# Regrouped TensorE passes in sort, attention scores and the last layer of a graph network kernel

## The chip, the cores and the metric

The kernel runs on one core of one Trainium2 chip. The time is the device time of one execution in microseconds; the kernel before was run three times. A core has five engines with a queue of instructions each: TensorE (PE in the profile, with its weight loads as PEld), VectorE (DVE), ScalarE (ACT), GpSimd (POOL) and SyncE (SP, which issues DMAs). They meet only at semaphores.

## The reference, cut to what matters

Four graph layers on 100000 nodes of 128 features and 50000 edges (sorted by dst), each with a residual and a layer norm:

```python
x = layernorm(x + gat(x, ...))            # 4 heads: score = h[src].a_src + h[dst].a_dst, softmax over src
x = layernorm(x + attention(x, Wq, Wk, Wv, Wo))   # e = Q[dst] . K[src]
x = layernorm(x + gcn(gcn(x)))
# last layer, per edge
h = silu(emb(edge_weight) @ mlp_w0 + mlp_b0)      # emb: 8 values, 64 wide
h = silu(h @ mlp_w1 + mlp_b1)
w = h @ mlp_w2 + mlp_b2                           # 128 wide: the radial weights
msg = products of w, x[src] @ W_up and the edge's direction   # 2 x 128 wide
x = layernorm(x + segment_sum(msg, dst) @ W_out)  # W_out: 256 x 128
```

## The kernel before

Edges are padded to 392 chunks of 128; an item is four chunks (512 edges), and there are 98 items. The program is a list of stages (`prepare`, `scores_and_sort`, `gat_softmax`, `gat_sums`, `first_layer`, `attention_scores`, `attention_softmax`, `second_layer`, `gcn_first`, `gcn_second`, `final_edges`) with a barrier of all engines after each.

Inside a stage each engine runs its own program, written as `pipeline(engine, (part, lag), ...)`: in slot q it runs its parts in the order listed, each on item q minus its lag. There is no planner; the order on an engine is this order, and an engine waits at each semaphore wait before it goes on. Buffers come in twos or fours (`[u % 2]`, `[u]`), and `wait_item(engine, sems, t, u, back)` waits until the item `back` before has freed the buffer.

`prepare` (line 201) loads the weights. ScalarE's queue issues them one after another (lines 298 to 333) and then computes a square root (335) for which VectorE waits (377).

`scores_and_sort` (line 451) does three things at once. GpSimd gathers, per item, the rows of `x` by dst and by src (514, 516), 8 indirect DMAs; before item q it waits until the buffer of item q-4 is stored (`xd_stored`) and turned (`turned`). TensorE turns both (735, 737) and multiplies them with the attention vectors (744, 745), ScalarE copies between (767, 768, 773), SP stores the gathered rows and the scores (795, 799). VectorE meanwhile sorts 65536 keys in SBUF; for some exchanges it needs TensorE to transpose its tiles (`flip`, 758). TensorE's program therefore runs its pipeline up to the slot in `TURN_SLOTS` (line 65), waits for `records_ready`, does the turn, and goes on: twenty turns, the last before slots 27, 27, 29 and 31. SP's program stops at slot 27 (`SORTED_SLOT`) for the sorted records. Then VectorE and ScalarE norm the nodes from slot 32 on (shift, statistics, scale, at 716, 1309 and 1352).

`attention_scores` (line 1440): GpSimd gathers rows by src (1472, 4 per item), SP loads the rows by dst (1483), TensorE turns these (1502) and multiplies with `wqk` (1509), VectorE takes the dot products (1566) and releases the gather buffer (`kept`). Beside this the radial network runs on the same items: first layer (1515, one product per chunk against `m0g`, 64 of 128 output rows used), silu on ScalarE (1547), second layer (1521), silu (1552), bias row and third layer (1527, 1529), a copy by ScalarE (1557), a store by SP (1487).

`final_edges` (line 1951): GpSimd gathers rows (2006) and scatters finished rows to the output (1998), in one program: gather of item q, then scatter of item q - `SCATTER_LAG`. ScalarE scales (2052), TensorE turns (2019), projects (2026), VectorE makes the messages of 2 x 128 columns (2075 to 2082), TensorE turns both halves (2034), VectorE scans both over the edges (2090), TensorE multiplies with `wout` in two parts (2042), VectorE adds the node and takes statistics (2097, 1309), ScalarE norms (1332, 1352).

## Time and profile before

| what | us |
|---|---|
| median of 3 runs | 5685.92 |
| the three runs | 5683.26, 5685.92, 5690.93 |
| profiled execution, whole | 5683.35 |
| its span from first to last instruction | 5681.4 |
| busy: PE, DVE, ACT, POOL | 3539.0, 3560.6, 2624.0, 3662.2 |
| mean granted TensorE clock | 0.764 |

The profile is of one execution. A group by line gives the busy time and the mean of one instruction and, behind the second bar, the idle time of that engine just before these instructions and what ended it; "issue" means that the engine waited for nothing that the profile shows.
### The profile page before, as it was taken

Reading aid. Unit: us, or ns where it says so; the run is one execution under the profiler, and the core shown is the slowest. Engines: PE = TensorE matmul, PEld = TensorE weight load, DVE = VectorE, ACT = ScalarE, POOL = GpSimd, SP = SyncE. Lnnn points to the kernel's source line nnn. Section 1 sums busy time; section 2 is a strip of 40 time slices with the busy share of each in tenths; the row PEclk is TensorE's granted clock in tenths of the full one; section 3 lists DMA queues with packets and bytes.
Section 4 is the critical chain, followed back from the end, with each engine's and each line's share of the span. In section 5 each row is a group of like instructions: output and inputs, shape, how many; then the busy total and the mean of one; then the engine's idle time right before and its main releaser. Section 6 shows DMA issues by size and latency. Waiting matters only on the chain. (4 is left out here: it accounts for less than half of the span.)

```text
span 5681.4 us, 83670 instructions
## 1 busy us (share of the span) xinstructions
PE 3539.0 (62%) x18822; PEld 2882.0 (51%) x18822; DVE 3560.6 (63%) x12705; ACT 2624.0 (46%) x6767; POOL 3662.2 (64%) x3928
## 2 busy tenths in 40 slices
PE   3546555499728881554999555455578866556654
PEld 2535555466415550444877444454555546555654
DVE  6587555466555554887222499644467768777776
ACT  0105666488628881555444244322245553333333
POOL 4767777677737772333777433477767767777777
PEclk9855555599869995777999777688767768787777
DMA  2327777588717774444888577566668764333332
GB/s 64 78 62 238 243 241 240 171 253 263 210 51 220 214 225 119 121 130 126 210 211 212 154 201 199 153 161 161 156 179 207 205 165 112 98 98 95 98 98 77
DMA packets 1287275, 925.52 MB, mean 163 GB/s; under 512 B 163260, under 2 KB 1174241, under 8 KB 1286899
## 3 DMA queue, kind: packets, MB, share of 16 engines
q1 hardware_dynamic: 1170800, 743.88, 45.7%
q0 software_dynamic: 112896, 179.36, 13.9%
q10 hardware_dynamic: 3458, 1.02, 0.1%
q14 instruction: 88, 0.72, 0.0%
q8 instruction: 33, 0.54, 0.0%
HBM read 506.86 MB, written 422.54 MB: 164 GB/s over the span
## 5 line engine op out<-in xcount | busy, mean ns | idle before, releaser
L994 POOL DMA_INDIRECT t_alpha<-gsm_raw,gsm_edge_idx x392 | 379.7, 969 | 197.0 <-issue 119.2
L194 PE MATMUL gs_tp<-kept_ident,gs_xs 128*128 128x128 f32 x784 | 271.2, 364 | 330.5 <-DMA gs_xs<-t_t,kept_idx_b 233.0
L2006 POOL DMA_INDIRECT mss_xs<-t_x,kept_idx_a x392 | 378.3, 965 | 147.3 <-issue 118.5
L514 POOL DMA_INDIRECT sort_xd<-in_x_dram,kept_dst_idx x392 | 376.8, 961 | 144.2 <-issue 117.9
L1998 POOL DMA_INDIRECT out_dram<-mss_o,kept_scat_idx x392 | 391.9, 1000 | 119.3 <-issue 118.7
L1865 POOL DMA_INDIRECT gs_xs<-t_z,kept_idx_a x392 | 381.8, 974 | 135.0 <-issue 119.2
L987 POOL DMA_INDIRECT gsm_raw<-t_al,gsm_from_idx x392 | 370.4, 945 | 142.0 <-issue 119.2
L516 POOL DMA_INDIRECT sort_xs<-in_x_dram,kept_src_idx x392 | 381.1, 972 | 119.5 <-issue 119.5
L1472 POOL DMA_INDIRECT asc_xs<-t_t,kept_idx_a x392 | 370.0, 944 | 136.0 <-issue 109.7
L1768 POOL DMA_INDIRECT gs_xs<-t_t,kept_idx_b x392 | 370.0, 944 | 128.2 <-issue 119.2
L2052 ACT ACTIVATE mss_xk<-mss_xs 128x128 f32<-128x128 f32 x392 | 125.1, 389 | 585.2 <-DMA mss_xs<-t_x,kept_idx_a 585.2
L1391 POOL TENSOR_TENSOR l_xb<-l_x,kept_bias 128x512 f32<-128x512 f32 x98 | 128.4, 1312 | 366.3 <-DMA l_x<-t_xdst 365.6
L2090 DVE TENSOR_TENSOR_SCAN mss_sc<-kept_cont,mss_sc,mss_tp 128x512 f32<-128x512 f32 (+1 forms) x196 | 240.2, 1267 | 183.2 <-PE mss_tp L2034 181.4
L1352 ACT ACTIVATE gsm_o<-gsm_y,gsm_nb,gsm_rs 128x128 f32<-128x128 f32 x784 | 323.5, 489 | 15.4 <-issue 15.1
L2019 PE MATMUL mss_xtp<-kept_ident,mss_xk 128*128 128x128 f32 x392 | 89.6, 372 | 384.3 <-ACT mss_xsT L2058 360.3
L194 PEld LDWEIGHTS gs_tp<-kept_ident,gs_xs 128*128 128x128 f32 x784 | 145.5, 186 | 359.1 <-DMA gs_xs<-t_t,kept_idx_b 204.9
L2042 PE MATMUL mss_op<-kept_wout,mss_sc 128*128 128x128 f32 x1568 | 309.2, 380 | 23.8 <-DVE mss_y L2097 23.7
L1566 DVE CUSTOM_DVE_ANT_0 asc_prod<-asc_qp,asc_xs 128x128 f32<-128x128 f32 x392 | 90.7, 287 | 368.7 <-DMA asc_xs<-t_t,kept_idx_a 347.1
L2042 PEld LDWEIGHTS mss_op<-kept_wout,mss_sc 128*128 128x128 f32 x1568 | 300.9, 295 | 26.7 <-issue 21.8
L1352 ACT ACTIVATE sort_o<-sort_x,sort_nb,sort_rs 128x128 f32<-128x128 f32 x792 | 312.0, 486 | 0.6 <-DMA t_t<-sort_o 0.6
L1809 ACT ACTIVATE gs_o<-gs_y,kept_dlastB 128x128 f32<-128x128 f32 x392 | 125.1, 390 | 381.1 <-DVE gs_y L1827 381.1
L1820 DVE TENSOR_TENSOR_SCAN gs_sc<-kept_cont,gs_sc,gs_tp 128x512 f32<-128x512 f32 (+1 forms) x98 | 125.4, 1280 | 273.1 <-PE gs_tp L195 272.1
(530 smaller groups left out, 11738.9 us busy)
## 6 DMA issues: line engine op xcount, KB each, us to landing
t_t<-sort_o SPq DMA_DIRECT2D x66, 792.0 KB
t_x<-gsm_o SPq DMA_DIRECT2D x196, 264.0 KB
sort_x<-in_x_dram SPq DMA_DIRECT2D x66, 768.0 KB
gsm_x<-t_t SPq DMA_DIRECT2D x196, 256.0 KB
t_z<-gsm_z SPq DMA_DIRECT2D x196, 256.0 KB
out_dram<-gsm_o SPq DMA_DIRECT2D x196, 256.0 KB
t_t<-l_o SPq DMA_DIRECT2D x98, 264.0 KB, 3.1
t_t<-ats_o SPq DMA_DIRECT2D x98, 264.0 KB, 3.9
```

The costliest lines, as they stand in the source:

```text
L194: pe.matmul(out, lhsT=a, rhs=ident[:], start=True, stop=False, is_transpose=True)
L514: pool.indirect_dma_start(xd[u][:, j, :], None, A["x"], bass.IndirectOffsetOnAxis(K["dst_idx"][:, c:c + 1], 0)).then_inc(gathered[u], 16)
L516: pool.indirect_dma_start(xs[u][:, j, :], None, A["x"], bass.IndirectOffsetOnAxis(K["src_idx"][:, c:c + 1], 0)).then_inc(gathered[u], 16)
L987: pool.indirect_dma_start(raw[:, c, 0:HEADS], None, T["al"], bass.IndirectOffsetOnAxis(from_idx[:, c:c + 1], 0)).then_inc(gathered[u], 16)
L994: pool.indirect_dma_start(T["alpha"], bass.IndirectOffsetOnAxis(edge_idx[:, c:c + 1], 0), raw[:, c, :], None).then_inc(scattered[u], 16)
L1352: ac = act.activation(norm["o"][u][:, g, :], norm["y"][u][:, g, :], ACT.Identity, bias=norm["nb"][u][:, g:g + 1], scale=norm["rs"][u][:, g ...
L1472: pool.indirect_dma_start(xs[u][:, j, :], None, T["t12"][0:EP + N], bass.IndirectOffsetOnAxis(K["idx_a"][:, c:c + 1], 0)).then_inc(gathere ...
L1768: pool.indirect_dma_start(xs[u][:, j, :], None, T["t12"], bass.IndirectOffsetOnAxis(K["idx_b"][:, c:c + 1], 0)).then_inc(gathered[u], 16)
L1865: pool.indirect_dma_start(xs[u][:, j, :], None, T["z1"], bass.IndirectOffsetOnAxis(K["idx_a"][:, c:c + 1], 0)).then_inc(gathered[u], 16)
L1998: pool.indirect_dma_start(T["out"], bass.IndirectOffsetOnAxis(K["scat_idx"][:, c:c + 1], 0), o[u][:, j, :], None, bounds_check=N - 1, oob_ ...
L2006: pool.indirect_dma_start(xs[u][:, j, :], None, T["x3"], bass.IndirectOffsetOnAxis(K["idx_a"][:, c:c + 1], 0)).then_inc(gathered[u], 16)
L2042: mm = pe.matmul(op[u % 2][:, j, :], sc[u][:, a, j * P:(j + 1) * P], K["wout"][:, a, :], start=(a == 0), stop=(a == parts - 1))
```

## The change

In sort the scores of an item are made from the turned side: two products with the attention vectors as weights and 512 edges as columns, giving a line of 4 rows, which ScalarE copies and TensorE turns back with four transposes. The turned tiles have two PSUM buffers each, lags grow, and SP stores scores five slots late in place of one. In attention scores the radial network takes two chunks at a time, one in rows 0 to 63 and one in rows 64 to 127: `m1` holds the second layer's weights twice on its diagonal, `m2` the third layer's in two halves side by side; the bias is added by VectorE, which takes over ScalarE's copy. In the last layer the messages are multiplied with `wout` ahead of the scan (they are turned, copied by ScalarE, reduced from 256 to 128 rows), scanned once, and turned back. `prepare` loads the doubled weights.

The core of the diff, context left out:

```diff
-SCATTER_LAG = 13
+SCATTER_LAG = 15
...
-    act.dma_start(K["m0"][0:NB, 0:64], A["L3_gnn_mlp_w0"]).then_inc(small_loaded, 16)
-    act.dma_start(K["m1"][0:64, 0:64], A["L3_gnn_mlp_w1"]).then_inc(small_loaded, 16)
-    act.dma_start(K["m2"][0:64, :], A["L3_gnn_mlp_w2"]).then_inc(small_loaded, 16)
-    act.dma_start(K["mb0"][0:64, :], A["L3_gnn_mlp_b0"].rearrange("(c a) -> c a", a=1)).then_inc(small_loaded, 16)
-    act.dma_start(K["mb1"][0:64, :], A["L3_gnn_mlp_b1"].rearrange("(c a) -> c a", a=1)).then_inc(small_loaded, 16)
+    for half in range(2):
+        rows_of = slice(64 * half, 64 * half + 64)
+        act.dma_start(K["m1"][rows_of, rows_of], A["L3_gnn_mlp_w1"]).then_inc(small_loaded, 16)
+        act.dma_start(K["m2"][rows_of, half, :], A["L3_gnn_mlp_w2"]).then_inc(small_loaded, 16)
+        act.dma_start(K["mb0"][rows_of, :], A["L3_gnn_mlp_b0"].rearrange("(c a) -> c a", a=1)).then_inc(small_loaded, 16)
+        act.dma_start(K["mb1"][rows_of, :], A["L3_gnn_mlp_b1"].rearrange("(c a) -> c a", a=1)).then_inc(small_loaded, 16)
...
-    dve.memset(K["m0"][:], 0.0)
-    dve.memset(K["mb0"][:], 0.0)
-    link(dve.memset(K["mb1"][:], 0.0))
...
-    link(dve.tensor_copy(shift[:], K["bias0"][:]))
+        dve.memset(sline[v][:], 0.0).then_inc(o_zeroed, 1)
...
+    link(dve.tensor_copy(shift, K["bias0"][:]))
     def shift_x(t, u):
-        dve.tensor_tensor(x[u][:], x[u][:], shift[:].unsqueeze(1).broadcast_to([P, WIDE, D]), ALU.add).then_inc(x_used[u], 1)
+        dve.tensor_tensor(x[u][:], x[u][:], shift.unsqueeze(1).broadcast_to([P, WIDE, D]), ALU.add).then_inc(x_used[u], 1)
...
     def turn(t, u):
-        wait_item(pe, copied, t, u, 1, 2)
-        for j in range(4):
-            pe.transpose(tpd[:, j, :], xd[u][:, j, :], K["ident"][:])
-        for j in range(4):
-            tr = pe.transpose(tps[:, j, :], xs[u][:, j, :], K["ident"][:])
+        wait_item(pe, copied, t, u, 2, 2)
+        for j in range(4):
+            pe.transpose(tpd[u % 2][:, j, :], xd[u][:, j, :], K["ident"][:])
+        for j in range(4):
+            tr = pe.transpose(tps[u % 2][:, j, :], xs[u][:, j, :], K["ident"][:])
     def score(t, u):
+        wait_item(pe, line_ready, t, u, 1)
+        pe.matmul(lp[0:HEADS, :], K["wa"][:, HEADS:8], xdT[u % 2][:].rearrange("p j i -> p (j i)"), start=True, stop=False)
+        pe.matmul(lp[0:HEADS, :], K["wa"][:, 0:HEADS], xsT[u % 2][:].rearrange("p j i -> p (j i)"), start=False, stop=True).then_inc(summed[u], 1)
+    def turn_line(t, u):
+        pe.wait_ge(line_ready[u], t + 1)
-            pe.matmul(sps[:, j, 0:HEADS], xdT[u % 2][:, j, :], K["wa"][:, HEADS:8], start=True, stop=False)
-            mm = pe.matmul(sps[:, j, 0:HEADS], xsT[u % 2][:, j, :], K["wa"][:, 0:HEADS], start=False, stop=True)
-        mm.then_inc(scored[u], 1)
-    parts = [(score, 1), (turn, 0)]
+            tr = pe.transpose(sps[:, j, :], sline[u % 2][:, j * P:(j + 1) * P], K["ident"][:])
+        tr.then_inc(scored[u], 1)
+    parts = [(turn_line, 3), (score, 2), (turn, 0)]
...
     def copy(t, u):
+        wait_item(act, summed, t, u, 2)
+        act.copy(xdT[u % 2][:], tpd[u % 2][:]).then_inc(copied[u], 1)
+        act.copy(xsT[u % 2][:], tps[u % 2][:]).then_inc(copied[u], 1)
+    def take_line(t, u):
+        act.wait_ge(summed[u], t + 1)
-        act.copy(xdT[u % 2][:], tpd[:]).then_inc(copied[u], 1)
-        act.copy(xsT[u % 2][:], tps[:]).then_inc(copied[u], 1)
+        act.copy(sline[u % 2][0:HEADS, :], lp[0:HEADS, :]).then_inc(line_ready[u], 1)
...
-    act.wait_ge(o_zeroed, 2)
+    act.wait_ge(o_zeroed, 4)
-             (take, 1), (copy, 0))
+             (take, 4), (take_line, 2), (copy, 1))
...
-    parts = [(store_o, BEFORE + 2, WIDES), (load_x, BEFORE - 2, WIDES), (store_al, 1), (store_xd, 0)]
+    parts = [(store_o, BEFORE + 2, WIDES), (load_x, BEFORE - 2, WIDES), (store_al, 5), (store_xd, 0)]
...
     def turn(t, u):
-        wait_item(pe, copied, t, u, 1)
-        for j in range(4):
-            tr = pe.transpose(tp[:, j, :], xd[u][:, j, :], K["ident"][:])
+        wait_item(pe, copied, t, u, 2)
+        for j in range(4):
+            tr = pe.transpose(tp[u % 2][:, j, :], xd[u][:, j, :], K["ident"][:])
...
     def first(t, u):
-        for j in range(4):
-            mm = pe.matmul(hp1[:, j, :], K["m0g"][:, (4 * u + j) % 8, :], radial_block(K, t, u), start=True, stop=True)
+        for pair in range(2):
+            mm = pe.matmul(hp1[:, pair, :], K["m0g"][:, 2 * (u % 2) + pair, :], radial_block(K, t, u), start=True, stop=True)
     def second(t, u):
-        pe.matmul(hp2[:].rearrange("p j i -> p (j i)"), K["m1"][:], h1[u % 2][:].rearrange("p j i -> p (j i)"),
+        pe.matmul(hp2[:, 0:2, :].rearrange("p j i -> p (j i)"), K["m1"][:], h1[u % 2][:].rearrange("p j i -> p (j i)"),
     def third(t, u):
-        pe.matmul(wp[:], K["row0"][:], K["mb2"][:].unsqueeze(1).broadcast_to([P, 4, D]), start=True, stop=False)
-        for j in range(4):
-            mm = pe.matmul(wp[:, j, :], h2[u % 2][:, j, :], K["m2"][:], start=False, stop=(j == 3))
+        for pair in range(2):
+            mm = pe.matmul(wp[:, 2 * pair:2 * pair + 2, :], h2[u % 2][:, pair, :], K["m2"][:], start=True, stop=True)
-    pipeline(pe, (third, 2), (second, 1), (multiply, 1), (first, 0), (turn, 0))
+    pipeline(pe, (third, 2), (second, 1), (multiply, 2), (first, 0), (turn, 0))
...
     def copy(t, u):
-        act.copy(xdT[u % 2][:], tp[:]).then_inc(copied[u], 1)
+        act.copy(xdT[u % 2][:], tp[u % 2][:]).then_inc(copied[u], 1)
     def first(t, u):
-        act.activation(h1[u % 2][:], hp1[:], ACT.Silu, bias=K["mb0"][:, 0:1]).then_inc(h1_done[u], 1)
+        act.activation(h1[u % 2][:], hp1[:, 0:2, :], ACT.Silu, bias=K["mb0"][:, 0:1]).then_inc(h1_done[u], 1)
     def second(t, u):
-        act.activation(h2[u % 2][:], hp2[:], ACT.Silu, bias=K["mb1"][:, 0:1]).then_inc(h2_done[u], 1)
-    def keep(t, u):
-        act.wait_ge(wp_ready[u], t + 1)
-        wait_item(act, w_stored, t, u, 4, 16)
-        act.copy(w[u][:], wp[:]).then_inc(w_ready[u], 1)
-    pipeline(act, (keep, 2), (second, 1), (first, 0), (copy, 0))
+        act.activation(h2[u % 2][:], hp2[:, 0:2, :], ACT.Silu, bias=K["mb1"][:, 0:1]).then_inc(h2_done[u], 1)
+    pipeline(act, (second, 1), (first, 0), (copy, 1))
...
-    pipeline(dve, (dot, 2))
+    def keep(t, u):
+        dve.wait_ge(wp_ready[u], t + 1)
+        wait_item(dve, w_stored, t, u, 4, 16)
+        dve.tensor_tensor(w[u][:], wp[:], K["mb2"][:].unsqueeze(1).broadcast_to([P, 4, D]), ALU.add).then_inc(w_ready[u], 1)
+    pipeline(dve, (keep, 2), (dot, 2))
...
     def load_y(t, u):
-    pipeline(sp, (load, 0), (load_y, 5))
+    pipeline(sp, (load, 0), (load_y, 7))
...
     def turn_sums(t, u):
-        wait_item(pe, scanned, t, u, 1)
+        wait_item(pe, msg_copied, t, u, 1)
     def reduce(t, u):
+        pe.wait_ge(msg_copied[u], t + 1)
+        wait_item(pe, scanned, t, u, 1)
+        for a in range(parts):
+            mm = pe.matmul(rp[:], K["wout"][:, a, :], mT[u % 2][:, a, :], start=(a == 0), stop=(a == parts - 1))
+        mm.then_inc(reduced_t[u], 1)
+    def turn_back(t, u):
-            for a in range(parts):
-                mm = pe.matmul(op[u % 2][:, j, :], sc[u][:, a, j * P:(j + 1) * P], K["wout"][:, a, :], start=(a == 0), stop=(a == parts - 1))
-        mm.then_inc(reduced[u], 1)
-    pipeline(pe, (turn_x, 1), (reduce, 7), (project, 3), (turn_sums, 5))
+            tr = pe.transpose(op[u % 2][:, j, :], sc[u][:, j * P:(j + 1) * P], K["ident"][:])
+        tr.then_inc(reduced[u], 1)
+    pipeline(pe, (turn_x, 1), (turn_back, 9), (project, 3), (reduce, 7), (turn_sums, 5))
...
-    pipeline(act, (copy_x, 2), (lambda t, u: norm_root(norm, act, t, u), 9), (scale_x, 0),
-             (lambda t, u: norm_apply(norm, act, t, u, scattered, 64), 10))
+    def copy_msg(t, u):
+        act.wait_ge(sums_turned[u], t + 1)
+        wait_item(act, reduced_t, t, u, 2)
+        for a in range(parts):
+            ac = act.copy(mT[u % 2][:, a, :], tp[:, a].rearrange("p j i -> p (j i)"))
+        ac.then_inc(msg_copied[u], 1)
+    pipeline(act, (copy_x, 2), (copy_msg, 6), (lambda t, u: norm_root(norm, act, t, u), 11), (scale_x, 0),
+             (lambda t, u: norm_apply(norm, act, t, u, scattered, 64), 12))
...
     def scan(t, u):
-        dve.wait_ge(sums_turned[u], t + 1)
+        dve.wait_ge(reduced_t[u], t + 1)
-        for a in range(parts):
-            sn = dve.tensor_tensor_scan(sc[u][:, a, :], goes_on(K, t, u), tp[:, a].rearrange("p j i -> p (j i)"),
-                                        sc[(u - 1) % BUFS][:, a, 4 * P - 1:4 * P], ALU.mult, ALU.add)
-        sn.then_inc(scanned[u], 1)
+        dve.tensor_tensor_scan(sc[u][:], goes_on(K, t, u), rp[:], sc[(u - 1) % BUFS][:, 4 * P - 1:4 * P],
+                               ALU.mult, ALU.add).then_inc(scanned[u], 1)
...
-    pipeline(dve, (scan, 6), (messages, 4), (combine, 8), (lambda t, u: norm_scale(norm, dve, t, u), 9))
+    pipeline(dve, (scan, 8), (messages, 4), (combine, 10), (lambda t, u: norm_scale(norm, dve, t, u), 11))
```

## Rows read from the trace of the kernel before

**Rows 1.** windows of three stretches: length, then busy us per engine (instructions), clock, DMA share, GB/s

```profile
380.00:700.00 320.00, 183.10 (x803) 167.99 (x803) 213.35 (x701) 170.16 (x469) 224.23 (x234) 0.50 0.69 212
2692.00:3182.00 490.00, 481.11 (x3136) 381.32 (x3136) 117.61 (x970) 239.68 (x393) 369.97 (x392) 0.99 0.83 210
...
4663.00:5673.00 1010.00, 580.83 (x3528) 556.15 (x3528) 744.17 (x2157) 343.67 (x980) 770.21 (x784) 0.78 0.37 97
```

**Rows 2.** groups by line, GpSimd: count, busy us, mean ns, idle us before and releasers

```profile
L1998 POOL DMA_INDIRECT out_dram<-mss_o,kept_scat_idx x392 | 391.9, 1000 | 119.3 <-issue 118.7 <-DMA out_dram<-mss_o,kept_scat_idx 0.3 <-ACT mss_o L1352 0.3
...
L516 POOL DMA_INDIRECT sort_xs<-in_x_dram,kept_src_idx x392 | 381.1, 972 | 119.5 <-issue 119.5
...
L2006 POOL DMA_INDIRECT mss_xs<-t_x,kept_idx_a x392 | 378.3, 965 | 147.3 <-issue 118.5 <-POOLq L93 28.1 <-ACT mss_o L1352 0.6
L514 POOL DMA_INDIRECT sort_xd<-in_x_dram,kept_dst_idx x392 | 376.8, 961 | 144.2 <-issue 117.9 <-DMA t_xdst<-sort_xd 26.0 <-PE sort_tps L737 0.3
...
L1472 POOL DMA_INDIRECT asc_xs<-t_t,kept_idx_a x392 | 370.0, 944 | 136.0 <-issue 109.7 <-POOLq L93 16.8 <-DMA t_xsrc<-asc_xs 9.4
```

**Rows 3.** timeline of sort: start us, length us, engine, line, [idle before, releaser]

```profile
397.14 0.94 POOL L514 DMA_INDIRECT sort_xd<-in_x_dram,kept_dst_idx  x1 [12.64 <-DMA t_xdst<-sort_xd]
...
429.61 1.02 POOL L514 DMA_INDIRECT sort_xd<-in_x_dram,kept_dst_idx  x1 [10.67 <-DMA t_xdst<-sort_xd]
...
442.38 1.97 PE L758 MATMUL sort_flip<-kept_ident,sort_merged 128*128 128x128 f32 x8 [9.28 <-DVEq L645]
...
448.20 0.51 SPq L795 DMA_DIRECT2D t_xdst<-sort_xd  x1
...
453.46 0.94 POOL L514 DMA_INDIRECT sort_xd<-in_x_dram,kept_dst_idx  x1 [2.36 <-DMA t_xdst<-sort_xd]
```

**Rows 4.** timeline of preparation's queue on ScalarE and of one memset in gat_sums

```profile
21.21 0.35 ACTq L319 DMA_DIRECT2D kept_m<-in_L_gnn_mlp_w_dram  x1
21.59 0.51 ACTq L320 DMA_DIRECT2D kept_m<-in_L_gnn_mlp_w_dram  x1
...
22.77 0.62 ACTq L322 DMA_DIRECT2D kept_mb<-in_L_gnn_mlp_b_dram  x1
...
30.70 0.43 DVE L378 TENSOR_SCALAR prep_rnorm<-prep_rnorm 128x512 f32<-128x512 f32 x1 [11.33 <-ACT prep_rnorm L335]
...
2195.09 0.91 DVE L1233 MEMSET kept_m0g<- 128x1024 f32 x1 [0.28 <-DVE kept_emb L1232]
```

**Rows 5.** timeline of sort, TensorE, scores and first turns of one item

```profile
427.71 0.59 PE L744 MATMUL sort_sps<-kept_wa,sort_xdT 128*128 128x4 f32 x2 [1.16 <-ACT sort_xsT L768]
...
431.15 1.09 PE L735 MATMUL sort_tpd<-kept_ident,sort_xd 128*128 128x128 f32 x4
432.04 1.06 PE L737 MATMUL sort_tps<-kept_ident,sort_xs 128*128 128x128 f32 x4
```

**Rows 6.** timeline of attention scores, TensorE, one item

```profile
2899.42 1.02 PE L1527 MATMUL asc_wp<-kept_mb,kept_row 128*128 128x512 f32 x2
2900.28 1.05 PE L1529 MATMUL asc_wp<-kept_m,asc_h 128*128 128x128 f32 x8
2901.17 1.02 PE L1521 MATMUL asc_hp<-asc_h,kept_m 128*128 128x512 f32 x2
...
2904.25 1.02 PE L1527 MATMUL asc_wp<-kept_mb,kept_row 128*128 128x512 f32 x2
```

**Rows 7.** groups by line of the last stage's window, VectorE

```profile
L2090 DVE TENSOR_TENSOR_SCAN mss_sc<-kept_cont,mss_sc,mss_tp 128x512 f32<-128x512 f32 (+1 forms) x196 | 240.2, 1267 | 183.2 <-PE mss_tp L2034 181.4 <-issue 1.7
...
L2097 DVE TENSOR_TENSOR mss_y<-mss_y,mss_op 128x512 f32<-128x512 f32 x98 | 66.6, 680 | 0.0
```

**Rows 8.** timeline of the last stage's end, ScalarE and GpSimd

```profile
5652.02 3.18 ACT L1352 ACTIVATE mss_o<-mss_y,mss_nb,mss_rs 128x128 f32<-128x128 f32 x8
...
5671.24 0.99 POOL L1998 DMA_INDIRECT out_dram<-mss_o,kept_scat_idx  x1 [0.31 <-issue]
```

**Rows 9.** windows, gcn_second

```profile
4134.00:4663.00 529.00, 423.32 (x1764) 290.13 (x1764) 377.32 (x1376) 280.69 (x882) 381.78 (x392) 0.70 0.77 196
```

More of the change, by code:

```diff
@@ L335, in _ @@
             nc.scalar.activation(rnorm[:], sq[:, :, 0], ACT.Sqrt).then_inc(norm_ready, 1)
-        N_SMALL = 2 * HEADS + 5 + 1 + 8 + 1
+        N_SMALL = 2 * HEADS + 8 + 1 + 8 + 1
         @block.vector
@@ L471, in scores_and_sort @@
         diff = sb("diff", [P, SORTF // 2])
-        tpd, tps = ps("tpd", [P, 4, P]), ps("tps", [P, 4, P])
+        sline = [sb(f"sline{v}", [P, 4 * P]) for v in range(2)]
+        tpd, tps = [ps(f"tpd{v}", [P, 4, P]) for v in range(2)], [ps(f"tps{v}", [P, 4, P]) for v in range(2)]
+        lp = ps("lp", [P, 4 * P])
         sps = ps("sps", [P, 4, P])
-        shift = ps("shift", [P, D])
         dst_ints = sb("dst_ints", [P, SORTF], I32)
@@ L493, in scores_and_sort @@
         flip = ps("flip", [P, 2, SORTF])
+        shift = flip[:, 0, 0:D]
+        summed, line_ready = sems("summed"), sems("line_ready")
         gathered, xd_stored, turned, copied = sems("gathered"), sems("xd_stored"), sems("turned"), sems("copied")
@@ L1449, in attention_scores @@
         rows = sb("rows", [P, 4, P])
-        h1 = [sb(f"h1{v}", [P, 4, P]) for v in range(2)]
-        h2 = [sb(f"h2{v}", [P, 4, P]) for v in range(2)]
+        h1 = [sb(f"h1{v}", [P, 2, P]) for v in range(2)]
+        h2 = [sb(f"h2{v}", [P, 2, P]) for v in range(2)]
         w = [sb(f"w{u}", [P, 4, D]) for u in range(BUFS)]
-        tp = ps("tp", [P, 4, P])
+        tp = [ps(f"tp{v}", [P, 4, P]) for v in range(2)]
         qp = [ps(f"qp{v}", [P, 4, D]) for v in range(2)]
@@ L1963, in final_edges @@
         o = [sb(f"o{u}", [P, 4, D]) for u in range(BUFS)]
-        sc = [sb(f"sc{u}", [P, parts, 4 * P]) for u in range(BUFS)]
+        sc = [sb(f"sc{u}", [P, 4 * P]) for u in range(BUFS)]
+        mT = [sb(f"mT{v}", [P, parts, 4 * P]) for v in range(2)]
         msg = [sb(f"msg{v}", [P, 4, 2 * D]) for v in range(2)]
@@ L1972, in final_edges @@
         xtp = ps("xtp", [P, 4, P])
+        rp = ps("rp", [P, 4 * P])
         up = [ps(f"up{v}", [P, 4, D]) for v in range(2)]
@@ L1976, in final_edges @@
         msg_ready, msg_chain, sums_turned, scanned = sems("msg_ready"), sems("msg_chain"), sems("sums_turned"), sems("scanned")
+        msg_copied, reduced_t = sems("msg_copied"), sems("reduced_t")
         reduced, combined, scattered, zero_set = sems("reduced"), sems("combined"), sems("scattered"), sem("zero_set")
@@ L2149, in kept @@
     K["bias0"], K["b0"], K["b1"], K["mb2"] = [sb(n, for_weights) for n in ("bias0", "b0", "b1", "mb2")]
-    K["m0"], K["m1"], K["m2"] = [sb(n, for_weights) for n in ("m0", "m1", "m2")]
+    K["m1"], K["m2"] = sb("m1", for_weights), sb("m2", [P, 2, D])
     K["row0"] = sb("row0", [P, P])
@@ L2175, in build @@
                 sb_radial = stage_makers(nc, radial, "kept")[0]
-                K["m0g"] = sb_radial("m0g", [P, 8, P])
+                K["m0g"] = sb_radial("m0g", [P, 4, P])
                 K["emb"] = sb_radial("emb", [P, EIGHTS * P])
```

2 lines of the change are left out of this document (1 added, 1 removed).

## The prediction

> **What bounds the kernel now.** I read the windows first, then the groups by line, then the timeline around the waits. The work is a row of stages with a barrier between them, so each touched stage has to be read by itself. In attention scores TensorE is busy 481 of 490 us and looks like the bound [rows 1]. It is not. In all three stages GpSimd issues the row gathers and scatters, one indirect DMA per 128 rows, and the column of idle time in the groups by line says "issue" for almost all of it: about 0.30 us per instruction in which GpSimd waited for nobody [rows 2]. Summed, busy and idle: sort 376.8 + 144.2 + 381.1 + 119.5 = 1021.6 us for 784 issues; attention scores 370.0 + 136.0 = 506.0, of which 16.8 is the stage's start, so 489.2 for 392; last stage 378.3 + 147.3 + 391.9 + 119.3 = 1036.8, of which 28.1 is the start, so 1008.7 for 784. Those three sums are 2519.6 us and are, within a few us of start and end, the three stages. GpSimd is therefore the clock of all three: 10.0 us per item in sort (8 gathers of 1.25), 4.99 in attention scores (4), 10.2 in the last stage (4 gathers, 4 scatters). An item is 512 edges and there are 98. The only time in which GpSimd waited for others is 26.0 us in sort [rows 2], and nearly all of it is three waits of 12.64, 10.67 and 2.36 us [rows 3]. What the change takes from TensorE, VectorE or ScalarE elsewhere lies beside GpSimd's issue.
>
> **The change part by part.**
>
> *Preparation.* ScalarE's queue issued m0, m1, m2, mb0, mb1; it will issue m1, m2, mb0, mb1 twice and no m0. VectorE waits 11.33 us for the square root that stands behind these issues on that queue [rows 4], so they are on the path. Added: m1 and m2 again, 22.77 - 21.59 = 1.18 us, and two biases at 0.62 and a gap of 0.03 (as 21.59 - 21.21 - 0.35) each, 1.30; removed: m0, 21.59 - 21.21 = 0.38. Net +2.1. The memsets ahead (one matrix fewer, one twice as wide, two small ones and a chained wait fewer) give back about 0.2. Taken: +1.9 us; bounds +1.5 and +2.3.
>
> *Table of the first radial weights.* It halves, and its memset with it: 0.91 us on VectorE, followed without a gap by the stage's chain [rows 4]. -0.45 us; not less than -0.5, not over 0 if the loads come later.
>
> *Sort, the waits of GpSimd.* TensorE runs its slots in program order with the sort's turns between them. When it stands at a turn, waiting for VectorE's sort, no later item is turned or scored. Gather q needs the xd buffer of item q-4 both stored and turned. Before, SP's store of xd in slot q stood behind the store of the scores of item q-1, and these came from TensorE behind the turn: after the flip that starts at 442.38 come eight score pairs, then SP issues the xd store at 448.20, and its landing releases GpSimd at 453.46 [rows 3]. Afterwards the score store is for item q-5, long ready, so the xd store goes as soon as the gather has landed. What is late next is the turn itself, still behind the flip. Its time at this clock: the 16 small score passes take 431.15 - 427.71 = 3.44 us and the 8 turns 432.04 + 1.06 - 431.15 = 1.95 [rows 5]. The new score is 2 matmuls of 512 columns in two passes each. These are 2048 columns, as many as the 16 passes of 128 columns had on the weight side; in attention scores 512 columns in two passes take 2900.28 - 2899.42 = 0.86 us at full clock and 8 passes of 128 columns 2901.17 - 2900.28 = 0.89 [rows 6], so the score costs the same 3.44. The four added turns of the line cost half of 1.95 less the pipeline's end, 0.89. Flips end at 444.1, and 0.9 + 3.4 + 1.9 = 6.2 us later, at 450.4, item 31 is turned and gather 35 may start, at 450.5 instead of 453.46: -3.0 us. GpSimd is there by then, because the wait before it, ended at 429.61, shortens by the same exchange by 1 to 2 us (without that it arrives at 451.1, which leaves -2.4). Bounds: at full clock the 6.2 becomes 3.1, GpSimd itself becomes the later one, and the gain is about -6; if the line's turns push TensorE behind VectorE's sort (in the densest place, two slots in a row, it had a margin of about one us), the sort's chain is later and the gain is gone: 0. Taken -3.0, for the row that it starts from has the low clock [rows 1].
>
> *Sort, elsewhere.* Per item ScalarE gets a copy of the line and TensorE one us; both sit in 10 us. The moved copy of the shift joins VectorE's chain (an estimate, 0.3 us) behind the last flip. At the end the last item's scores come one copy and one set of turns later (about +1.5 us), but the last norm item of ScalarE, which stood between the copies and the score's copy, has gone ahead. Taken 0; bounds -1.5 and +1.5.
>
> *Attention scores.* TensorE before, per item: bias row, four products, second layer, q, first layer, turn: 2904.25 - 2899.42 = 4.83 us [rows 6], just under GpSimd's 4.99. After: third layer 2 x 256 columns in two passes, 0.86; second 0.43; q 0.89; first 0.45; turn 0.44 (four passes of 128 columns each): 3.07 us. Saved 1.76 us x 98 = 172 us of TensorE, all beside GpSimd: 0. VectorE takes the add that replaces ScalarE's copy, about 0.68 us by the nearest add of this shape [rows 7], in a stage in which it is busy 118 of 490 us [rows 1]. The new wait: VectorE's add stands before the dot in its slot, so the dot of an item, and behind it the release of GpSimd's buffer, now wait for the third layer; that layer waits for the add of the item before. At full clock this ring has several us of room in 5, and four gather buffers cover some 10 more. Taken 0; bounds -1 (start and end) and the first rival's price.
>
> *Last stage.* One scan instead of two: VectorE -1.27 x 98 = -120 us (half of 240.2) [rows 7] of 1010, TensorE four turns more, ScalarE two copies (1.2 us) per item in 10.2. GpSimd waited for them 0.3 to 0.6 us in all [rows 2]. The chain from gather to scatter is two slots longer and the scatter lag two items longer. The number of GpSimd's issues is the same, so the stage is unless a scatter comes too early. At the end, the last item's rows were normed at 5652.02 + 3.18 = 5655.2 and their scatters are the last four, up to 5671.24 [rows 8], beginning three issues of 1.29 us earlier at 5667.4: 12 us of room, and the last gather will be issued 8 x 1.29 = 10.3 us sooner, against two slots more. A slot is an estimate: the last gather was issued 14 items of scatters, 56 x 1.29 = 72 us, before the end, at 5600, and the ten slots from there to 5655 took 5.5 us each; two are 11, so 12 us of room stay 11. Taken 0; bounds -2 and +5.
> Is there anything in that -2? GpSimd's issues here are longer (means 965 and 1000 ns) than in attention scores (944), whose VectorE works from PSUM [rows 2]. If that came from VectorE's busy time as such, 392 x (21 + 16) ns = 14 us of excess (16 over the usual 984 of a scatter, an estimate) would shrink with 120/744 of VectorE's work, by 2 us. The Trainium skill, SBUF — State Buffer, section Who interferes with whom, says instead that a VectorE instruction with at most one SBUF input outside the two-port modes does not contend with GpSimd; the scan reads one side from PSUM and the messages' products stay, so by the page this is 0. The rows alone leave 0 to -2.
>
> **Sum.** +1.9 - 0.45 - 3.0 + 0 + 0 + 0 = -1.6 us. The profiled execution took 5683.35 us for a span of 5681.4 (1.95 around it), and lies 2.6 under the median of 5685.92, inside the spread of 7.7. Against it: 5681.8; as a median: 5684.3.
>
> **The rivals.**
> *First: slower, by TensorE's clock in attention scores.* Before, TensorE leaves no gaps and is granted 0.99; after, it is busy 3.07 of 4.99 us at full clock and will idle in each item. In sort, with 183 of 320 us busy, it was granted 0.50 throughout, in gcn second with 423 of 529 only 0.70 [rows 1, 9]. At the low level the item takes 3584 columns (third 1024, second 512, q 1024, first 512, turn 512) x 1.68 ns (3.44 us for 2048 [rows 5]) = 6.0 us, more than GpSimd's 4.99; 98 x 1.0 = +99 us if it stayed there. It decides from the point where over two thirds of the stage is at the low level, (4.99 - 3.07)/(6.0 - 3.07) = 0.66, a mean clock under 0.67, or where one low stretch is so long that the buffers' 10 us are used up, about ten items. Against it: at the low level TensorE would have no gap left here, while in sort it had gaps at the low level, and gcn second is still granted 0.70. A tenth of the full effect already leaves the 0.2%.
> The Trainium skill, TensorE: Matmul & The Clock Gate, section HAM oscillation, speaks against the change here: bursts of matmuls shorter than the waits between them are throttled again and again and each starts slow. By that rule it would be this rival; the rows of gcn second [rows 9] agree that the clock oscillates, not that it holds a saturated engine down.
> *Second: slower, by late scatters.* If the longer chain is late at the start of the last stage (first scatter 64 gathers x 1.25 = 80 us after the first gather, chain 12 slots of 5 us plus VectorE's and TensorE's backlog) or at its end, GpSimd waits once, +3 to +12 us: total near 5692.
> *Third: faster, all waits of sort go.* If the turns caught up too, 26 us: 5660. Against it: gather q still needs item q-4 turned behind the flip.
> *Fourth: faster in proportion to TensorE's time in attention scores*, where it is the busiest engine: 172 us less, 5514. This would need TensorE to be what GpSimd waits for; its idle column says otherwise.
>
> **Chances.** Forecast 0.76; first rival 0.10 (of it 0.03 too small to see); second 0.07 (half of it within 0.2%); third and fourth and any other gain together 0.07. A measurement of this kernel tells some 0.2%, 11 us, from no change. Faster 0.07, same 0.81, slower 0.12. Range 5676 to 5698: the forecast with the bounds (-6 to +5), the spread of medians, and the second rival.
>
> **What would show it.** GpSimd's five groups have the same counts and means, and its waits for others in sort fall from 26.0 to 20 to 24 us, ended by the turn and not by the xd store. The square root in preparation 2 us later. Attention scores still about 490 us with TensorE busy far less and granted 0.7 to 0.9, GpSimd's idle still "issue". Last stage still 1009 us from first to last issue. I am wrong if GpSimd waits in attention scores for the dot (first rival), if an issue itself gets longer or shorter, or if sort's end moves by more than 6 us.

## The result: 5788.0 us, 102 us slower, all of it in a stage that was forecast at -3

The kernel after takes 5787.97 us (median of 8 runs, 5786.33 to 5789.44); the kernel before, run beside it, 5685.67 (8 runs, 5683.26 to 5690.93). The ratio is 1.0178, with a 95% interval of 1.0167 to 1.0190. The profiled spans are 5785.2 and 5681.4 us, 103.8 apart. The forecast was 5684.3 in a range of 5676 to 5698, with 0.12 for slower: wrong in sign and size, and the cause is none of the four rivals.

The first thing to read is where the difference starts. Start of each stage's first GpSimd work, in us:

| stage | before | after | difference |
|---|---|---|---|
| sort, first gather | 61.0 | 62.6 | +1.6 |
| gat_softmax, first gather | 1105.1 | 1208.6 | +103.5 |
| attention scores | 2692.5 | 2795.8 | +103.3 |
| gcn_first | 3629.5 | 3734.7 | +105.2 |
| last stage | 4663.6 | 4768.1 | +104.5 |
| end | 5681.4 | 5785.2 | +103.8 |

Preparation costs 1.6, sort 102, everything behind it within 2 us of nothing. The two stages in which most TensorE and VectorE work was saved moved by nothing.

The groups of GpSimd in the kernel after, beside [rows 2]:

```profile
L2013 POOL DMA_INDIRECT out_dram<-mss_o,kept_scat_idx x392 | 392.2, 1001 | 119.3 <-issue 117.8 <-ACT mss_o L1364 0.9 <-DMA out_dram<-mss_o,kept_scat_idx 0.6
...
L517 POOL DMA_INDIRECT sort_xs<-in_x_dram,kept_src_idx x392 | 379.5, 968 | 127.7 <-issue 127.4 <-PE sort_tps L739 0.3
L515 POOL DMA_INDIRECT sort_xd<-in_x_dram,kept_dst_idx x392 | 378.5, 966 | 200.3 <-PE sort_tps L739 100.2 <-issue 100.1
L2021 POOL DMA_INDIRECT mss_xs<-t_x,kept_idx_a x392 | 376.6, 961 | 146.0 <-issue 119.1 <-POOLq L93 26.8
```

An issue costs what it did before. But GpSimd now waits 100.2 us for TensorE's turns in sort, where it waited 26.0 for three stores. From the first gather to the end of the last, sort takes 1085.7 us in place of 1021.3: +64.4. From the last gather to the next stage's first gather it is 60.3 us in place of 22.8: +37.4. With the 1.6 of preparation these are 103.4 of the 103.8. (Not all of the longer wait is added time: the column "issue" of the same two groups falls from 237.4 to 227.5.)

The windows of the same stretches (columns as in [rows 1]) for the kernel after: the first is sort's 380 to 700, the second sort with norms throughout, then attention scores and the last stage.

```profile
380.00:700.00 320.00, 148.97 (x457) 60.50 (x458) 187.19 (x597) 153.54 (x418) 209.21 (x218) 0.69 0.67 181
700.00:1000.00 300.00, 150.56 (x435) 58.24 (x436) 149.28 (x597) 178.07 (x486) 203.99 (x217) 0.69 0.77 215
2795.00:3285.00 490.00, 358.67 (x2156) 315.76 (x2156) 181.31 (x1068) 140.69 (x295) 370.01 (x392) 0.93 0.82 210
4768.00:5776.00 1008.00, 579.13 (x2744) 434.14 (x2744) 629.35 (x2059) 438.51 (x1176) 768.82 (x784) 0.82 0.37 98
```

In the second window no engine is near full: TensorE is busy 151 of 300 us, ScalarE 178, VectorE 149, GpSimd 204. Yet the stage is slow. That is what a ring looks like: engines that wait for each other in turn. The timeline of TensorE and ScalarE shows it, one slot of sort in the kernel after:

```profile
810.33 0.14 ACT L785 COPY sort_al<-sort_sps 128x16 f32<-128x16 f32 x1
...
810.61 1.09 PE L752 MATMUL sort_sps<-kept_ident,sort_sline 128*128 128x128 f32 x4 [5.06 <-ACT sort_al L785]
...
811.63 1.87 PE L745 MATMUL sort_lp<-sort_xdT,kept_wa 128*4 128x512 f32 x2
...
813.30 1.91 PE L746 MATMUL sort_lp<-sort_xsT,kept_wa 128*4 128x512 f32 x2
815.14 0.80 PE L737 MATMUL sort_tpd<-kept_ident,sort_xd 128*128 128x128 f32 x4
...
815.25 0.58 ACT L780 COPY sort_sline<-sort_lp 4x512 f32<-4x512 f32 x1 [4.78 <-PE sort_lp L746]
...
816.21 0.57 ACT L775 COPY sort_xsT<-sort_tps 128x512 f32<-128x512 f32 x1
816.68 4.72 ACT L1364 ACTIVATE sort_o<-sort_x,sort_nb,sort_rs 128x128 f32<-128x128 f32 x12
821.31 0.29 ACT L790 ACTIVATE sort_sd<-sort_mv,kept_quarter_eps 128x12 f32<-128x12 f32 x1
...
821.70 0.14 ACT L785 COPY sort_al<-sort_sps 128x16 f32<-128x16 f32 x1
...
821.99 1.08 PE L752 MATMUL sort_sps<-kept_ident,sort_sline 128*128 128x128 f32 x4 [5.61 <-ACT sort_al L785]
```

The reader is to see two brackets: TensorE's `turn_line` waited 5.06 us for ScalarE's `take`, and ScalarE's `take_line` waited 4.78 us for TensorE's scores. While one works, the other stands. In slot q TensorE runs turn_line(q-3), score(q-2), turn(q); ScalarE runs norm, roots, take(q-4), take_line(q-2), copy(q-1). There is one buffer `sps`, so turn_line(q-3) waits until take(q-4) has read it, and take(q-4) stands in ScalarE's slot q, the same slot, behind the norm. And take_line(q-2) waits for score(q-2) of TensorE's slot q, which stands behind turn_line. The period is the whole round: turn of the line and scores 4.64 (810.61 to 815.25), three copies 1.43 (to 816.68), norm 4.63 (to 821.31), roots 0.39, take and the way back 0.29: 11.38 us. GpSimd asks for 10.0. The slot shown is one of the longer ones: between 500 and 1080 us the takes stand 10.6 to 11.4 us apart, 11.1 in the mean.

Now the tail. GpSimd is only as far ahead as its four buffers let it be, and once its last gather has landed the ring still has slots of 11 us to run: the take and the turn it releases stand at 1153.9, 1165.3, 1176.7 and 1187.3. Before, the last items went through at the pace of their arrival. Not all of the +37.4 is the ring's: with the ring open the same stretch still takes 26.3 us; the experiment on the scores' store, below, says why.

### The profile page after: what moved, and what is told of

Read it like the earlier page. It is cut to its first block and busy times, and to the rows that moved or that the text cites. A ratio compares the mean times of both kernels' runs of the same rounds, so it can differ in the third digit from the quotient of the medians.

```text
span 5785.2 us, 79244 instructions
## 1 busy us (share of the span) xinstructions
PE 3405.3 (59%) x16274; PEld 2420.3 (42%) x16274; DVE 3507.0 (61%) x12704; ACT 2661.1 (46%) x6963; POOL 3664.5 (63%) x3928
## 5 line engine op out<-in xcount | busy, mean ns | idle before, releaser
L515 POOL DMA_INDIRECT sort_xd<-in_x_dram,kept_dst_idx x392 | 378.5, 966 | 200.3 <-PE sort_tps L739 100.2
L2013 POOL DMA_INDIRECT out_dram<-mss_o,kept_scat_idx x392 | 392.2, 1001 | 119.3 <-issue 117.8
L780 ACT COPY sort_sline<-sort_lp 4x512 f32<-4x512 f32 x98 | 56.4, 575 | 626.3 <-PE sort_lp L746 626.3
L752 PE MATMUL sort_sps<-kept_ident,sort_sline 128*128 128x128 f32 x392 | 100.1, 407 | 380.2 <-ACT sort_al L785 380.1
L2116 DVE TENSOR_TENSOR_SCAN mss_sc<-kept_cont,mss_sc,mss_rp 128x512 f32<-128x512 f32 (+1 forms) x98 | 125.5, 1280 | 261.0 <-PE mss_rp L2056 260.6
L1164 PEld LDWEIGHTS gsm_hp<-kept_w,gsm_zT 128*128 128x128 f32 x1568 | 221.0, 204 | 101.8 <-issue 101.8
```

What stands on the lines that cost most here:

```text
L515: pool.indirect_dma_start(xd[u][:, j, :], None, A["x"], bass.IndirectOffsetOnAxis(K["dst_idx"][:, c:c + 1], 0)).then_inc(gathered[u], 16)
L1164: mm = pe.matmul(hp[u % 2][:, j, :], zT[u % 2][:, j, :], K["w1"][:], start=False, stop=(j == 3))
L2013: pool.indirect_dma_start(T["out"], bass.IndirectOffsetOnAxis(K["scat_idx"][:, c:c + 1], 0), o[u][:, j, :], None, bounds_check=N - 1, oob_ ...
```

## The experiments

Theory R: the ring above, which exists because of where `take` stands (one slot's lag), is the whole loss. Theory W: the added passes and the copy are too much work beside the norm. The first four kernels ran together; the kernel before took 5682.99 there (19 runs, 5675.89 to 5693.17).

**One number in the kernel after**, which opens the ring and takes no work away:

```diff
-    (take, 4), (take_line, 2), (copy, 1))
+    (take, 3), (take_line, 2), (copy, 1))
```

> Theory R (a ring of waits): in sort, TensorE's slot begins with the turns of the score line, which wait for ScalarE's take of the item before (al_ready); with a lag of 4 that take stands in ScalarE's same slot, behind 12 norm instructions (4.7 us) and two roots, and ScalarE's next line copy waits for TensorE's scores. The two engines then run one after the other, 11.1 us a slot against GpSimd's 10.0. With a lag of 3 the take is one slot earlier and the work is the same. R expects the slot back at 10.0 us, no wait of GpSimd for the turns after the last flip, and 5680 to 5690 us in all. Theory W (load): the line copy, four more turns and long score passes fill the slot of TensorE and ScalarE; the lag changes nothing, 5780 to 5795 us.

Measured: 5684.7 us (10 runs, 5680.05 to 5691.18), ratio to before 1.0002 (0.9992 to 1.0012). All of the loss is gone with all of the work still there. Its timeline, the same instructions, from the profile of its slowest run. TensorE's turn of the line, which needs the take of the item before, now finds it done in ScalarE's slot before and goes straight on from the turns; the take of the same item then waits 0.93 us for it:

```profile
787.93 1.06 PE L739 MATMUL sort_tps<-kept_ident,sort_xs 128*128 128x128 f32 x4
...
788.75 0.29 ACT L792 ACTIVATE sort_sd<-sort_mv,kept_eps 128x12 f32<-128x12 f32 x1
788.79 1.06 PE L752 MATMUL sort_sps<-kept_ident,sort_sline 128*128 128x128 f32 x4
...
789.97 0.17 ACT L785 COPY sort_al<-sort_sps 128x16 f32<-128x16 f32 x1 [0.93 <-PE sort_sps L752]
...
797.74 1.11 PE L737 MATMUL sort_tpd<-kept_ident,sort_xd 128*128 128x128 f32 x4 [5.54 <-DMA sort_xs<-in_x_dram,kept_src_idx]
```

The long wait of TensorE is now for the gathered rows: GpSimd sets the pace again, with 10.0 us an item. The window of the same 300 us shows more items done than in the kernel after:

```profile
700.00:1000.00 300.00, 157.75 (x481) 80.04 (x479) 168.13 (x660) 202.95 (x539) 226.82 (x241) 0.72 0.82 238
```

**The lag stays 4, but the take goes first in ScalarE's slot**, ahead of the norm (`pipeline(act, (take, 4), (norm ...), (root ...), (take_line, 2), (copy, 1))`):

> The lag of the take stays 4, but it is put first in ScalarE's slot, ahead of the norm of 12. R: the ring loses the norm and the roots (5.3 us) and is 6 us long, the slot is 10.0 us again, 5680 to 5695 us. W: as the changed kernel, 5780 to 5795 us.

Measured: 5688.18 us (one run), GpSimd's waits for TensorE 22.4 us in sort. So it is not the lag as such. With the take first, the norm and the roots run beside TensorE's part of the round and not ahead of it, and the ring is short enough.

**A ring put into the kernel before**, with no pass or copy added:

```diff
-    (take, 1), (copy, 0))
+    (take, 2), (copy, 0))
...
-    (store_al, 1), (store_xd, 0)]
+    (store_al, 2), (store_xd, 0)]
```

> The kernel before, with no work added: only the lag of ScalarE's take goes from 1 to 2 (and SP's store of the scores with it), so that TensorE's scores wait for a take in ScalarE's same slot. R: a ring of scores 3.4 and turns 1.95 (low clock), two copies 1.1, norm 4.7, roots 0.5, take 0.15 and some 0.4 of semaphores, 12.2 us at the low clock and 9.5 at the full one, against 10.0; with a mixed clock 10.5 to 12 us over some 63 slots, 5720 to 5815 us. W: nothing is added, 5680 to 5692 us.

Measured: 5812.42 us (4 runs, 5810.27 to 5817.31), ratio 1.0234 (1.0216 to 1.0251). The two numbers alone make the kernel before slower than the whole change does. (The second, SP's, has to go with the first.) Its timeline in sort:

```profile
802.38 0.16 ACT L773 COPY sort_al<-sort_sps 128x16 f32<-128x16 f32 x1
...
802.59 0.59 PE L744 MATMUL sort_sps<-kept_wa,sort_xdT 128*128 128x4 f32 x2 [6.22 <-ACT sort_al L773]
...
808.01 0.58 ACT L767 COPY sort_xdT<-sort_tpd 128x512 f32<-128x512 f32 x1 [5.47 <-PE sort_tps L737]
...
808.96 4.73 ACT L1352 ACTIVATE sort_o<-sort_x,sort_nb,sort_rs 128x128 f32<-128x128 f32 x12
...
814.28 0.56 PE L744 MATMUL sort_sps<-kept_wa,sort_xdT 128*128 128x4 f32 x2 [6.31 <-ACT sort_al L773]
```

The same two brackets, and a round of 11.69 us. It is longer than that of the kernel after because here the turns stand in it too, at a granted clock of 0.50.

**Everything but sort** (the whole function `scores_and_sort` is that of the kernel before; preparation, attention scores and the last stage are changed):

> The changed kernel with the sort stage of before; preparation, attention scores and last layer are the changed ones. R and W: the loss was in sort alone, 5680 to 5692 us (preparation +1.6, the last stage -1.3 by the two profiles). A theory that the clock or transfers of the other stages lose something expects over 5700.

Measured: 5683.2 us (10 runs, 5678.12 to 5686.57), ratio 1.0001 (0.9991 to 1.0011). The other three parts together are worth nothing that can be measured, as forecast.

**The ring made longer**, and the same addition where it is open. It separates R from W by the size of an effect:

```diff
+            def apply(t, u):
+                act.wait_ge(norm["scale_ready"][u], t + 1)
+                wait_item(act, spare_done, t, u, 1)
+                for g in range(3):
+                    ac = act.activation(spare[:, g, :], norm["y"][u][:, g, :], ACT.Identity, bias=..., scale=...)
+                ac.then_inc(spare_done[u], 1)
+                norm_apply(norm, act, t, u, o_stored)
-            pipeline(act, (lambda t, u: norm_apply(norm, act, t, u, o_stored), BEFORE + 1, WIDES), ...
+            pipeline(act, (apply, BEFORE + 1, WIDES), ...
```

> The kernel after with 3 extra norm instructions of ScalarE per norm item in sort, into a spare tile that nobody reads; at 0.39 us each (12 took 4.72) that is +1.18 us ahead of the two roots and the take, for 66 items. Theory R (ring: scores, copies, norm, take of the scores and turn of the line follow one another, because the turn of a slot waits for a take that stands behind the norm in the same slot): every item is longer by the full 1.18, 11.1 to 12.3 us, and the stage by 66 x 1.18 = 78 us and a few at its end: about 5788 + 80 = 5868 (5858 to 5880). Theory W (load: what is too much is the work of an engine, not its order): ScalarE was busy about 7.5 of 11.1 us an item, so 1.18 more fits into its idle time and the total stays within 10 us of 5788.

> The same 3 extra norm instructions of ScalarE per item in the kernel with the take of the scores at lag 3 (5684.7). Theory R: there the take is of a score made a slot before, the ring is open and only ScalarE's own sum counts, 7.6 + 1.2 = 8.8 us an item, under GpSimd's 10.0: total within 6 us of 5684.7, while the same addition to the kernel after costs 80. Theory W: as in the other kernel, nothing or the same addition in both.

Measured, one run each: 5873.94 and 5683.99 us; one run of the kernel before beside them took 5679.81. The same 66 x 1.18 us of ScalarE cost the kernel after 86 us and the one with the open ring nothing that one run can show. By the traces the takes of the kernel after, between 500 us and the last gathers, stand 12.28 us apart in place of 11.09: +1.19 for the 1.18 added. At the end of sort the two traces of the kernel after are 79.5 us apart, at the end 86.7; the last 7 grew in stages that the addition doesn't touch. GpSimd's groups, first with the closed ring, then with the open one:

```profile
L516 POOL DMA_INDIRECT sort_xd<-in_x_dram,kept_dst_idx x392 | 379.1, 967 | 272.8 <-PE sort_tps L740 172.6 <-issue 100.3
```

```profile
L516 POOL DMA_INDIRECT sort_xd<-in_x_dram,kept_dst_idx x392 | 377.2, 962 | 139.5 <-issue 118.5 <-PE sort_tps L740 21.0
```

The wait rises from 100.2 to 172.6 and in the other stays at 21.0. R is shown from three sides: opened, built anew, lengthened.

**The term of -3.0 by itself**, the kernel before with `(store_al, 1)` made `(store_al, 5)`:

> The kernel before with one number changed: SP stores the scores five slots late in place of one, so that the store of the gathered rows no longer stands behind it. It tests the term of -3.0 us by itself: GpSimd's three waits in sort (12.64, 10.67, 2.36, ended by the landing of that store) should now be ended by TensorE's turns and sum to 20 to 23 in place of 25.7; the total, 5680 to 5686, can't show it. If the waits keep their lengths and their releaser, the exchange behind the term was read wrongly, and what e1 showed (21.4) came from TensorE's regrouped passes.

Measured: 5696.07 us (one run). GpSimd's three waits, beside [rows 3]:

```profile
396.44 1.29 POOL L514 DMA_INDIRECT sort_xd<-in_x_dram,kept_dst_idx  x1 [12.15 <-PE sort_tps L737]
428.34 1.25 POOL L514 DMA_INDIRECT sort_xd<-in_x_dram,kept_dst_idx  x1 [9.82 <-PE sort_tps L737]
451.14 0.94 POOL L514 DMA_INDIRECT sort_xd<-in_x_dram,kept_dst_idx  x1 [1.00 <-PE sort_tps L737]
```

23.0 in place of 25.7, all three ended by the turn: -2.7 where -3.0 was forecast. The total is a single run, 10 us above the expected band and 16.3 above the one run of the kernel before beside it (5679.81). Its profiled span is 12.6 us longer than that of the kernel before, and 5.3 of these are there when sort ends: the score stores come five slots late at the end too, SP issues the last four in a row where one was left before, and the next stage's first gather comes 29.2 us after the last one in place of 22.8.

```profile
1092.98 2.93 SPq L799 DMA_DIRECT2D t_al<-sort_al  x4
```

The other 7.3 us grew in stages that this edit doesn't touch. The busy time of GpSimd's seven groups of gathers and scatters behind sort is 7.6 us more in this execution (the gathers of attention scores take 946 ns in place of 944, those of gcn_second 982 in place of 974). The profile of the kernel with the take at lag 3, its slowest run, shows the same: 4.7 us grown behind sort, 4.6 more in these groups. Why an execution has longer issues stays open.

**A version faster than both.** The trace of the kernel with the take at lag 3 shows two more stalls. The first is in sort: GpSimd waits 21.4 us because TensorE stands at a turn for VectorE's sort, long before the records are ready:

```profile
387.00 1.11 PE L765 MATMUL sort_flip<-kept_ident,sort_ends 128*128 128x128 f32 x4 [21.03 <-DVEq L681]
...
421.97 1.97 PE L765 MATMUL sort_flip<-kept_ident,sort_merged 128*128 128x128 f32 x8 [21.70 <-DVEq L646]
...
444.78 1.97 PE L765 MATMUL sort_flip<-kept_ident,sort_merged 128*128 128x128 f32 x8 [13.19 <-DVEq L646]
```

With the take left at lag 3, four of the turns get later places:

```diff
-TURN_SLOTS = [..., 25, 27, 27, 29, 31]
+TURN_SLOTS = [..., 25, 28, 28, 31, 33]
```

> The kernel with the take at lag 3 (5684.7), and four places of TensorE's turns for the sort moved later: before slots 28, 28, 31, 33 in place of 27, 27, 29, 31. TensorE reached these turns 21, 22 and 13 us before VectorE had the records ready and stood there, with two gathered items unturned behind it; GpSimd waited 10.62, 9.56 and 1.20 us for those. With one or two slots done first GpSimd's waits should fall from 21.4 to at most 5, VectorE's sort should end no later than 2 us later, and the total be 16 to 20 us less: 5667. Rival: what GpSimd gains is lost again because VectorE's sort waits for the slot in front of its turn (each up to 6 us), and the norms with it, or because ScalarE's first norm root now stands in front of copies: total within 5 us of 5685.

The last three kernels ran together with the kernel before, which took 5686.02 there (21 runs, 5681.11 to 5689.96). Measured: 5682.36 us (10 runs, 5678.83 to 5685.32), ratio 0.9995 (0.9986 to 1.0004). The total is that of the rival, within 5 us of 5685 and no different from the kernel before; the 16 to 20 us didn't come. Of the waits half are gone: 12.0 us are left, of which one is 1.30 and one 10.34, and the second is new:

```profile
456.27 0.30 ACT L790 ACTIVATE sort_sd<-sort_mv,kept_quarter_eps 128x12 f32<-128x12 f32 x1 [26.76 <-DVE sort_mv L1335]
...
457.35 1.12 PE L752 MATMUL sort_sps<-kept_ident,sort_sline 128*128 128x128 f32 x4 [10.26 <-ACT sort_sline L780]
...
463.47 0.94 POOL L515 DMA_INDIRECT sort_xd<-in_x_dram,kept_dst_idx  x1 [10.34 <-PE sort_tps L739]
```

ScalarE's first norm root, in slot 32, waits 26.76 us for VectorE, which is still sorting, and the copies that TensorE needs stand behind it. That is the second half of the rival. Its first half did not happen: VectorE's sort ends only 0.3 us later (first statistics at 455.56 in place of 455.22). From first to last gather sort is 9.5 us shorter than with the take at lag 3 alone (1009.7 in place of 1019.2), and 1.7 of them are lost again behind the last gather.

**And the square root in preparation ahead of the small loads**, the second stall. It is moved in e7's kernel and then in the kernel before, which also gets the later places and the scores' store five slots late:

```diff
+            act.wait_ge(sumsq_ready, 1)
+            nc.scalar.activation(rnorm[:], sq[:, :, 0], ACT.Sqrt).then_inc(norm_ready, 1)
             for half in range(2):
                 rows_of = slice(64 * half, 64 * half + 64)
...
-            act.wait_ge(sumsq_ready, 1)
-            nc.scalar.activation(rnorm[:], sq[:, :, 0], ACT.Sqrt).then_inc(norm_ready, 1)
```

> e7, and in preparation ScalarE's square root moved ahead of the loads of the last layer's small weights in the program (it stood behind 25 DMA issues from 20.76 to 30.22 us while its input was ready at 19.3). The root can end at 20.8 + 1.3 + 0.9 = 23.0 in place of 32.4: VectorE's chain and everything behind it 9.4 us sooner, if the loads, now 2.2 us later, are still in before VectorE's wait at about 44. Total 5667 - 9 = 5658 (5652 to 5664), faster than both kernels. Rival: the loads become the last wait and half of it is given back.

> The kernel before with the same two moves (places 28, 28, 31, 33; root ahead of the small loads) and the scores' store five slots late, which the later places need. It tells whether the change is worth anything once its ring is open and the stalls are gone: if GpSimd is the clock of all three stages, as the prediction had it, then this kernel equals e8_slots_root within 8 us: 5656 to 5662, with the root 1.2 to 1.6 us sooner here for want of the added loads. Rival: TensorE's and VectorE's saved work in attention scores and the last stage shows once sort stalls less, and e8 is faster by 10 us or more.

Measured: 5669.64 us (8 runs, 5666.12 to 5674.04), ratio to before 0.9974 (0.9963 to 0.9984), and 5670.76 (8 runs, 5668.85 to 5673.23), ratio 0.9973 (0.9963 to 0.9984). Sort's first gather comes at 53.6 us in place of 62.9 in e7, which is -9.3 where -9.4 was expected (the root had stood behind 17 issues in that stretch, not 25). Both totals are 9 to 15 us over what I had written; most of that is e7's shortfall, for the sum of e8 started from its 5667. Both kernels are 0.3% faster than the kernel before, with the intervals clear of 1, and equal to each other. So with the same two moves the change itself is worth nothing.

## Why the prediction was wrong

*What bounds the kernel*: right. GpSimd's issue sets all three stages as long as nobody holds it up; 122 us less of TensorE in attention scores (481.1 to 358.7; forecast 172) and 115 less of VectorE in the last stage (forecast 120) moved neither. The pace of sort is 10.0 us an item in the stretch of 700 to 1000 us (241 gathers in 300 us); over the stage, without the three waits, it is (1021.6 - 26.0) / 98 = 10.2.

*Preparation +1.9 and memset -0.45*: both right. Sort's first gather comes 1.6 us later, and the memset, which stands in `gat_sums`, takes 0.485 us in place of 0.912, -0.43.

*Sort, the waits of GpSimd, -3.0*: right as a mechanism. In the kernel with the open ring they sum to 10.62 + 9.56 + 1.20 = 21.4 in place of 25.7, -4.3, with TensorE's turn as the releaser; the exchange alone gave -2.7. In the kernel after the first two are 11.33 and 9.71 in place of 12.64 and 10.67; the third stands already among the ring's waits. The sum has a small slip: the flips end at 442.38 + 1.97 = 444.35 by the row and not at 444.1, which makes it -2.7.

*Sort, elsewhere, 0 in bounds of -1.5 to +1.5*: this step failed. It said: "Per item ScalarE gets a copy of the line and TensorE one us; both sit in 10 us". That compares each engine's own sum with the period and is true: with the open ring ScalarE's work is 6.8 us an item (202.95 of 300 us for 30 items), TensorE's 5.3 (157.75), both under 10, and there they fit. But it was the only thing that I compared. For attention scores the prediction walked the new ring and its room; for sort, where ScalarE carries a 4.7 us norm ahead of its parts, it didn't. All of its terms could be had from the trace of before: norm, roots, copies, 3.44 us for the scores and 0.98 for half of the turns [rows 5]. 3.44 + 0.98 + 1.4 + 4.7 + 0.4 + 0.3 = 11.2, against 10.0. What had to be read from the code was that take(q-4) and turn_line(q-3) meet in one slot: -4 and -3, and a buffer that allows one item, make a distance of 0 slots. In the kernel before the distance is one (take of q-1, awaited by the score of slot q+1). The measured size of the step in place of the 0: about +64 during the gathers and +37 behind them. Of these the ring alone is 66.5 and 34.0, as the kernel with the open ring has 1019.2 and 26.3 us there. The prediction's own sign, sort's end moved by more than 6 us, names the stage.

The same step said "at the end the last item's scores come one copy and one set of turns later (about +1.5 us)". With the ring open the tail is 26.3 in place of 22.8 us, +3.5. The kernel before with nothing changed but the late score store has 29.2, so that store, which the prediction took for a gain only, is enough to account for it.

*Attention scores, 0*: right; first to last issue 489.2 us in place of 489.1. The first rival feared the granted clock: it is 0.93 in place of 0.99 [rows 1], far from the 0.67 from which it decides; 66 of the 490 us were at the low level, at most 7.0 in a row. TensorE is busy 3.66 us an item, where 3.07 was summed up, so 1.3 us are left for gaps. The Trainium skill, TensorE: Matmul & The Clock Gate, section HAM oscillation, tells of matmul work that is shorter than the wait behind it and starts slow each time. The prediction set it against this change, but its own sum, 3.07 us of work and 1.92 without, is not that case. VectorE took over 63.7 us (117.6 to 181.3), where 98 x 0.68 = 67 was reckoned.

*Last stage, 0*: right; 1007.3 us from first gather to last scatter in place of 1008.7. VectorE fell by 115 us (744.2 to 629.4; forecast 120, which is half of the busy time of the scans; 1.27 x 98 would be 124). GpSimd's means are 961 and 1001 ns in place of 965 and 1000, 1.2 us less in all. Over all runs the busy time of the two groups is 769.7 to 771.2 us with the old last stage (four traces) and 767.8 to 770.9 with the new one (eight), so a gain of up to 2 us from less VectorE work is neither shown nor excluded. The Trainium skill, SBUF — State Buffer, section Who interferes with whom, says that VectorE work with at most one SBUF input, outside the two-port modes, doesn't contend with GpSimd; these traces don't speak against it. Late scatters (second rival) cost nothing: GpSimd's waits for others are 1.5 us.

*The total.* The kernel with the open ring came out at 5684.7 where 5684.3 was forecast for this one. That is within a noise of 11 us and shows no more than that nothing large was left beside the ring; +3.5 at sort's end and -4.3 in the waits all but cancel. The chances don't quite add up: 0.76 with the two parts too small to see, 0.03 and 0.035, is 0.825 for the same, and slower is 0.105 in place of 0.12.

## What to carry to other kernels

When a change alters lags in a pipeline of in-order engines, write down each cross-engine wait with its distance in slots: the lag of the waiting part plus the items that the wait looks back, minus the lag of the producing part. Here it is 3 + 1 - 4 = 0 for `turn_line` and `take`, and with the take at lag 3 it is 1. A cycle that comes back to its start only one slot later has as its period the sum of everything on it, with all that merely stands in front on the same engine; compare that sum with the pace, not only each engine's busy time. In these profiles the ring is two engines that each wait some half of the period for the other while neither is above about 60% busy. One slot of lag or another place in the slot removed it with all the work left in; less work on the cycle was not tried.
